# Turned context chunks kept in DRAM between two attentions, with slot-ordered contexts

## The diff under test

The first attention stores each batch's turned slots `T` (512 KB) in DRAM, together with a table of the places of all twelve chunks, slots first. The last chunk is always slot 0. The second attention loads its contexts slot by slot through that table, loads the turned slots instead of turning them, and turns the other eight chunks only. The 92 overlapping columns stand first, and both attentions' scores, exponentials and maxima leave them out.

```diff
 # first attention, DMA queue
+                    def store_turned(b):
+                        sp.wait_ge(ring_free, filled("k", b, KD - 1))
+                        sp.dma_start(turned_dram[b], T[b % 3][:].rearrange("p k w -> p (k w)")).then_inc(t_out[b % 3], 16)
                     for b in range(B):
                         if b >= NCR:
                             sp.wait_ge(pv_done, b - NCR + 1)
                         load_context_parts(b)
...
+                        elif b >= NCR:
+                            store_turned(b - 4)
 # first attention, TensorE
-                            pe.matmul(SP[b % 2][0:S, 0:W], XT[b % 2][:, k, :], T[b % 2][:, k, :], start=k == 0, stop=False)
+                            pe.matmul(SP[b % 2][0:S, SKIP:W], XT[b % 2][:, k, :], T[b % 3][:, k, SKIP:W], start=k == 0, stop=False)
 # first attention, ScalarE
+                            if t + 2 >= 3:
+                                act.wait_ge(t_out[(t + 2) % 3], 16 * ((t + 2) // 3))
...
 # contexts of the second attention
-            sp.dma_start(c[:, 0:MC - 1, :], ctx_mem[b, 0:(MC - 1) * P, :].rearrange("(p c) d -> p c d", c=MC - 1)).then_inc(landed, 16)
-            sp.dma_start(c[0:MT, MC - 1, :], ctx_mem[b, (MC - 1) * P:M, :]).then_inc(landed, 16)
+            rows = [sp.value_load(places[0:1, b * MC + n:b * MC + n + 1], min_val=0, max_val=B * M - P) for n in some]
+            for n, row in zip(some, rows):
+                sp.dma_start(c[:, n, :], context_rows[bass.ds(row, P), :]).then_inc(landed, 16)
 # second attention
+            TURNED = [(k, c0) for k in range(KD) for c0 in range(SLOTS, MC, 4)]
+                    def load_turned(b):
+                        if b:
+                            sp.wait_ge(scores_full, 3 * b)
+                        sp.dma_start(T[:, :, 0:SLOTS * P], turned_dram[b].rearrange("p (k w) -> p k w", k=KD)).then_inc(t_in, 16)
+                    def load(b):
+                        if b >= NCR:
+                            sp.wait_ge(pv_done, b - NCR + 1)
+                        elif b > 2:
+                            sp.wait_ge(xhat, b - 2)
+                        load_slots(sp, PLACES, b, CR[b % NCR], ctx_in[b % NCR])
+                    load_turned(0)
+                    load_places(sp, PLACES, places_in)
+                    for b in range(2, NCR):
+                        load(b)
+                    load_turned(1)
+                    for t in range(B):
+                        if t + 2 < B:
+                            load_turned(t + 2)
+                        if NCR <= t + 4 < B:
+                            load(t + 4)
 # second attention, TensorE
+                        pe.wait_ge(t_in, 16 * (b + 1))
...
-                        for n in range(KD * TG):
+                        for n in range(PARTS):
...
-                            if t + 2 < B:
+                            if t + 2 < B and n < len(TURNED):
                                 turn_context(t + 2, n)
 # experts' stage: the contexts of batches 0 and 1 in twelve steps instead of two
-                        if i in (60, 70):
+                        if 60 <= i < 60 + MC:
```

More of the change, by code:

```diff
@@ L115, in flamingo_kernel @@
         tern_scale = keep("tern_scale", [P, 8])
+        places_dram = nc.dram_tensor("places_dram", (B, MC), I32, kind="Internal").ap()
+        turned_dram = nc.dram_tensor("turned_dram", (B, P, KD * SLOTS * P), F32, kind="Internal").ap()
         picking = whole.enter_context(ExitStack())
@@ L142, in attend_picked @@
             W = SLOTS * P
+            SKIP = MC * P - M
             with ExitStack() as ctx:
@@ L157, in attend_picked @@
                 act_c, iota_c, key = sb("act_c", [B, MC]), sb("iota_c", [B, MC]), sb("key", [B, MC])
-                best, ge, ids = sb("best", [B, 8]), sb("ge", [B, 8]), sb("ids", [B, 8])
+                best, ge, ids = sb("best", [B, 8]), sb("ge", [B, 8]), sb("ids", [B, MC])
+                key_left, best_left, ge_left = sb("key_left", [B, MC]), sb("best_left", [B, 8]), sb("ge_left", [B, 8])
+                start_all, place_all = sb("start_all", [B, MC]), sb("place_all", [B, MC], I32)
                 row_of, bias_of = sb("row_of", [B, 1]), sb("bias_of", [B, 1])
@@ L167, in attend_picked @@
                 XHAT, XT = [sb(f"XHAT{n}", [P, D]) for n in range(2)], [sb(f"XT{n}", [P, KD, S]) for n in range(2)]
-                T = [sb(f"T{n}", [P, KD, W]) for n in range(2)]
+                T = [sb(f"T{n}", [P, KD, W]) for n in range(3)]
                 PR, PT = [sb(f"PR{n}", [P, W]) for n in range(2)], [sb(f"PT{n}", [P, SLOTS, S]) for n in range(2)]
@@ L177, in attend_picked @@
                 long_ready, long_out = sig("long_ready"), sig("long_out")
+                places_ready, places_out = sig("places_ready"), sig("places_out")
+                t_out = [sig(f"t_out{n}") for n in range(3)]
                 place_t, wide_ready, wide_t, scalars = sig("place_t"), sig("wide_ready"), sig("wide_t"), sig("scalars")
@@ L231, in _ @@
                             load_rows(b // 2 + 2)
+                        if b == NCR - 1:
+                            store_turned(0)
+                            store_turned(1)
+                        elif b >= NCR:
+                            store_turned(b - 4)
+                        if b == NCR:
+                            sp.wait_ge(places_ready, 1)
+                            sp.dma_start(places_dram, place_all[:]).then_inc(places_out, 16)
+                    for b in range(B - 4, B):
+                        store_turned(b)
+                    for n in range(3):
+                        sp.wait_ge(t_out[n], 16 * len(range(n, B, 3)))
+                    sp.wait_ge(places_out, 16)
                     sp.wait_ge(long_ready, 1)
@@ L245, in _ @@
                     pool.wait_ge(consts, 6)
+                    for p in PR:
+                        pool.memset(p[:, 0:SKIP], 0.0).then_inc(blank, 1)
                     pool.affine_select(out=ident[:], in_=ident[:], compare_op=ALU.not_equal, fill=1.0, base=0,
@@ L295, in scores @@
                         for k in range(KD):
-                            pe.matmul(SP[b % 2][0:S, 0:W], XT[b % 2][:, k, :], T[b % 2][:, k, :], start=k == 0, stop=False)
-                        pe.matmul(SP[b % 2][0:S, 0:W], pick_row[:, cols(b, S)], picked_bias[:], start=False, stop=True).then_inc(scores_full, 1)
+                            pe.matmul(SP[b % 2][0:S, SKIP:W], XT[b % 2][:, k, :], T[b % 3][:, k, SKIP:W], start=k == 0, stop=False)
+                        pe.matmul(SP[b % 2][0:S, SKIP:W], pick_row[:, cols(b, S)], picked_bias[:, SKIP:W], start=False, stop=True).then_inc(scores_full, 1)
                     def turn_probs(b):
                         pe.wait_ge(probs, b + 1)
+                        if b < 2:
+                            pe.wait_ge(blank, 2)
                         out_ = take_ring("p", b)
@@ L352, in _ @@
                                 act.wait_ge(ring_full, filled("p", t - 1))
-                            act.activation(PR[(t + 1) % 2][0:S, :], SP[(t + 1) % 2][0:S, 0:W], ACT.Exp, bias=neg[0:S, t + 1:t + 2],
+                            act.activation(PR[(t + 1) % 2][0:S, SKIP:W], SP[(t + 1) % 2][0:S, SKIP:W], ACT.Exp, bias=neg[0:S, t + 1:t + 2],
                                            accum_out=total[0:S, t + 1:t + 2]).then_inc(probs, 1)
@@ L401, in _ @@
                     follow(dve.tensor_reduce(act_c[:, MC - 1:MC], mask_u8[:, (MC - 1) * P:M], AX.X, ALU.max))
-                    follow(dve.scalar_tensor_tensor(out=key[:], in0=act_c[:], scalar=32.0, in1=iota_c[:], op0=ALU.mult, op1=ALU.add))
+                    dve.memset(key[:, MC - 1:MC], -1.0)
+                    dve.memset(ids[:, 0:1], float(MC - 1))
+                    follow(dve.scalar_tensor_tensor(out=key[:, 0:MC - 1], in0=act_c[:, 0:MC - 1], scalar=32.0, in1=iota_c[:, 0:MC - 1],
+                                                    op0=ALU.mult, op1=ALU.add))
                     follow(dve.max(best[:], key[:]))
                     follow(dve.tensor_scalar(ge[:], best[:], 32.0, None, ALU.is_ge))
-                    follow(dve.scalar_tensor_tensor(out=ids[:], in0=ge[:], scalar=-32.0, in1=best[:], op0=ALU.mult, op1=ALU.add))
+                    follow(dve.scalar_tensor_tensor(out=ids[:, 1:9], in0=ge[:], scalar=-32.0, in1=best[:], op0=ALU.mult, op1=ALU.add))
                     follow(dve.tensor_scalar(start[:], ids[:, 0:SLOTS], float(P), float(M - P), ALU.mult, ALU.min))
@@ L439, in _, with other_places @@
                     dve.sem_inc(scalars, 1)
+                    def other_places():
+                        follow(dve.match_replace(key_left[:], best[:], key[:], -2.0))
+                        follow(dve.max(best_left[:], key_left[:]))
+                        follow(dve.tensor_scalar(ge_left[:], best_left[:], 32.0, None, ALU.is_ge))
+                        follow(dve.scalar_tensor_tensor(out=ids[:, 9:MC], in0=ge_left[:, 0:MC - 9], scalar=-32.0, in1=best_left[:, 0:MC - 9],
```

(66 more changed lines are left out.)

23 lines of the change are left out of this document (7 added, 16 removed).

## The computation

```python
x = x + tanh(g_xattn[0]) * masked_attention(layernorm(x), c, mask)   # softmax over the unmasked rows of c
x = x + tanh(g_ffn[0])   * experts(layernorm(x))                     # 16 experts, 4 per row, and a shared one
# second attention: the 54 greatest scores of a row are kept
q = layernorm(x) @ W_q.T
s = coef * q @ c.T ; s = where(s < 54th greatest, -inf, s)
x = x + tanh(g_xattn[1]) * (softmax(s) @ c @ W_o.T)
x = x + tanh(g_ffn[1])   * ternary_ffn(layernorm(x))
```

## Baseline

| quantity | value |
|---|---|
| time, median of 3 runs | 1496.9 us (1494.29 to 1498.56) |
| profiled execution: time, span | 1497.02 us, 1495.3 us |
| first attention, 80 to 120 us: PE, DVE, ACT busy of 40 us | 40.00, 21.61, 16.76 us |
| second attention, 1000 to 1050 us: PE, DVE, ACT busy of 50 us | 49.91, 42.70, 29.00 us |
| TensorE clock granted in both stretches, share of full | 1.00 |
| DMA in 80 to 120 us: share, rate | 0.33, 96 GB/s |
| DMA in 1050 to 1100 us: share, rate | 0.35, 117 GB/s |
| second attention, 32 exponentials: first and last start | 804.3, 1300.6 us |

### Its profile

One profiled execution on the slowest core, in us unless ns is written; L12 is line 12 of the kernel. 1 busy time (PEld: TensorE's weight loads), 2 busy tenths in 40 slices (PEclk: granted clock), 3 DMA queues, 4 the chain that ended last, 5 costly groups with the idle time before them and its releaser, 6 DMA issues. The chain is left out here.

```text
span 1495.3 us, 26574 instructions
## 1 busy us (share of the span) xinstructions
PE 1372.4 (92%) x8114; PEld 1102.2 (74%) x8114; DVE 915.1 (61%) x3102; ACT 691.2 (46%) x1477; POOL 406.3 (27%) x422
## 2 busy tenths in 40 slices
PE   4999948999997999999975999999999999869998
PEld 2666638899885777777753787787787787759997
DVE  3555535654552552443317788888888888836665
ACT  2444424445443445444434555655655655325553
POOL 3111024565660000000036444434444421110000
PEclk9999979999998999999978999999999999979999
DMA  5433234343345333443342333333333322000001
GB/s 136 139 101 100 74 104 122 83 114 109 94 148 179 110 110 95 149 149 111 110 138 84 108 108 123 128 107 123 125 110 124 126 96 80 1 2 12 23 23 33
DMA packets 101166, 149.93 MB, mean 100 GB/s; under 512 B 17385, under 2 KB 88666, under 8 KB 96922
## 3 DMA queue, kind: packets, MB, share of 16 engines
q1 hardware_dynamic: 84506, 120.97, 25.7%
q0 software_dynamic: 16512, 27.14, 6.4%
HBM read 111.08 MB, written 36.92 MB: 99 GB/s over the span
## 5 line engine op out<-in xcount | busy, mean ns | idle before, releaser
L1271 POOL DMA_INDIRECT a1c_GY<-rows_y,POS x128 | 146.3, 1143 | 206.3 <-POOLq L2227 169.5
L1361 PE MATMUL a1c_O<-a1c_PT,a1c_CR 128*128 128x100 f32 x1536 | 197.7, 274 | 0.0
L1361 PEld LDWEIGHTS a1c_O<-a1c_PT,a1c_CR 128*128 128x128 f32 x1536 | 186.9, 193 | 0.9 <-ACT a1c_PT L1402 0.9
L1319 PE MATMUL a1c_S<-a1c_T,a1c_Q 128*100 128x482 f32 (+1 forms) x384 | 164.3, 578 | 1.8 <-ACT a1c_Q L1402 1.0
L1402 ACT ACTIVATE a1c_T<-a1c_ring 128x512 f32<-128x512 f32 x192 | 114.0, 597 | 95.2 <-PE a1c_ring L1343 94.5
L2328 PE MATMUL e_GU<-WG,e_XT 128*128 x460 | 156.7, 463 | 0.1
L2484 DVE TENSOR_TENSOR e_HS<-e_HS,e_GU 128x176 f32<-128x176 f32 x115 | 38.8, 338 | 171.0 <-ACT e_HS L2396 171.0
L1283 POOL TENSOR_SCALAR a1c_sure<-a1c_left,a1c_fin,gains 100x1 f32<-100x1 f32 x32 | 61.1, 1911 | 267.5 <-DVE a1c_fin L1553 267.5
L1343 PE MATMUL a1c_ring<-ident,a1c_CR 128*128 128x128 f32 x768 | 118.9, 282 | 14.0 <-ACT a1c_XT L1402 10.6
L1319 PEld LDWEIGHTS a1c_S<-a1c_T,a1c_Q 128*100 128x100 f32 x384 | 62.0, 168 | 79.7 <-issue 78.3
L1814 POOL DMA_INDIRECT rows_x<-m_XROW,POS x96 | 99.3, 1035 | 74.0 <-DVE m_XROW L2116 46.6
(11 more groups left out here) (340 smaller groups left out, 3170.7 us busy)
## 6 DMA issues: line engine op xcount, KB each, us to landing
a1c_CR<-in_ctx_dram SPq DMA_DIRECT2D x32, 1408.0 KB
p_CR<-in_ctx_dram SPq DMA_DIRECT2D x128, 128.0 KB, 2.2
e_XR<-rows_x SPq DMA_DIRECT2D x115, 136.0 KB, 2.1
rows_y<-e_YO SPq DMA_DIRECT2D x115, 128.0 KB, 1.7
a1c_CR<-_ffn_expert_gate_up_dram SPq DMA_DIRECT2D x16, 352.0 KB
out_dram<-XN SPq DMA_DIRECT2D x16, 200.0 KB
a1c_CR<-n_L_ffn_expert_down_dram SPq DMA_DIRECT2D x16, 176.0 KB, 5.1
rows_x<-a1c_CR SPq DMA_DIRECT2D x1, 2176.0 KB, 9.4
```

Source lines behind the costliest of these rows:

```text
L1271: pool.indirect_dma_start(GY[b % FLY][0:S, k, :], None, rows_y, bass.IndirectOffsetOnAxis(POS[0:S, b * TOP_EXPERTS + k:b * TOP_EXPERTS + k ...
L1319: last = pe.matmul(SP[n][0:S, 0:w], Q[:, k, :], T[:, k, c0:c0 + w], start=k == 0, stop=k == KD - 1)
L1361: last = pe.matmul(OB[:, k * S:(k + 1) * S], CR[b % NCR][:, c, k * P:(k + 1) * P], PT[:, c, :], start=c == 0, stop=c == MC - 1)
```

## Timing with the edit

Change in run time: +5.2%.

The changed kernel took 1574.15 us (median of 4 runs, 1572.1 to 1575.27), the kernel before 1495.6 us in the same comparison: a ratio of 1.0521, 95% interval 1.0499 to 1.0544. It is slower by 79 us; the prediction was 1463 us.

What follows compares the result with a forecast made beforehand. The prediction took TensorE to bound both attentions: 1497 - 12 (first attention) - 28 (second attention) + 6 (its later start, table waits and small operations) = 1463 us, range 1449 to 1482 us.

Steps and rivals of the forecast that it cites:

- no other engine or queue takes over: Both attentions: condition under which the work TensorE no longer does should shorten the kernel.
- the table and all small operations: Waits for the table of places and the extra small operations: about 1 us more.
- It fits: Queue traffic: first attention 1.05 MB, 4.4 of a batch's 5.1 us; second 1.9 MB, 8 us, inside the period.
- The strongest way to the other side: Second attention's queue sustains only 117 GB/s, 16.4 us per batch; first attention's stores stall; about 1515 us; slower: chance 0.05.
- VectorE can take up to 15.1 us: Second attention: VectorE waits 2.05 us per batch for scores, so the period can fall from 16.0 to 15.1 us.
- TensorE bounds the second attention.: Second attention: TensorE busy 49.91 of 50 us, so less TensorE work should shorten the kernel.
- The savings: TensorE: first attention 0.39 us per batch, 12 us over 32; second 0.9 us per batch, 27 us plus about 1.
- The start of the second attention, "5 us": Second batch's turned chunks queue behind three contexts of 1.5 MB, some 19 us; loss taken as 5 us.

## Review

### Why the prediction was wrong

**The cause of the loss: the engine that issues the loads.** The step that failed is the prediction's condition that no other engine or queue takes over. It weighed the new traffic by its bytes, found that they fit, and put the instructions that start it at nothing. Each slot that is loaded through the table of places costs SyncE, which issues the loads, 0.58 us to read its row into a register and 0.50 us to issue; a batch of the second attention went from two plain loads to twelve such slots and one load more, 6.9 + 6.3 + 0.5 us of serial work after the buffer is free. The turned slots, last in that row, came up to 2.9 us after TensorE wanted them, in every other batch, and behind 11 of 12 such stops TensorE's granted clock was at its lower level (1.2 GHz) for a while, which cost some 1.8 us more. The same work stretched twelve steps of the experts' stage from 2.49 to 3.77 us, filled the round of the first attention (5.35 us, with one stop of 10.2 us for the table, where the prediction gave the table and all small operations 1 us), and held the second batch's scores back at the start of the second attention. With the places alone read ahead of the wait the kernel took 1528.44 us in place of 1574.15. With all transfers kept and only their issue rearranged (the places read ahead of the wait, the stores issued by ScalarE, the second batch's slots loaded sooner, the early slots spread over more steps) it took 1491.71 us: 82 us less, more than the whole loss of 79. The Trainium skill, in "DMA: Bandwidth & Descriptors", section "Issuing engines are not separate DMA queues", says that issuing from several engines saves only the sequencer's time to start a transfer, usually small beside the transfer. It was not small here: a load of 128 KB took 0.50 us to issue, and 0.58 us before that for its row, where its bytes take 0.56 us at the 235 GB/s or so of the loads before the change. With 32 stores moved to ScalarE's queue and the table's store behind the last load, the first attention became 15 us shorter.

**"It fits", for the bytes.** The prediction had the first attention's doubled traffic fit into a batch (5.1 us by its count; 5.33 us were measured before) and the second attention's into its period. Right: with the issue work rearranged the first attention ran at 210 GB/s and the second at 170 GB/s with TensorE full in both. The amount was too low for the second: 170 GB/s over 14.83 us are 2.5 MB per batch, not 1.9 MB, which it had moved before the change already (117 GB/s over 16.01 us). The strongest way to the other side, a queue that sustains no more than its mean of 117 GB/s and a time of 1515 us, had the direction by luck, for a cause that these rates refute. The Trainium skill's "Perfetto Trace Analysis", section "What "DMA-bound" means", names the issuing engine's sequencer as a limit beside the DMA engines, seen as a solid track of DMA slices. In this trace the issuing engine set the pace, but its track was not solid: behind each wait for a buffer (60.8 us in 14 waits from 860 to 1100 us) came 6.9 us of register reads that count as no slice, and then 6.3 us of DMA issues.

**"VectorE can take up to 15.1 us", the second step that failed.** The prediction took VectorE's wait of 2.05 us per batch for slack. It was a part of a loop: VectorE's maximum releases ScalarE's exponentials, these stand ahead of ScalarE's score copies, and VectorE waits for the copies. That loop took 16.01 us before the change and 16.02 us after the issue work was repaired, whatever TensorE saved. With the exponentials moved behind the copies the period fell to 14.83 us and the kernel took 1460.07 us. That this is near the 1463 us forecast is luck: it needs the new order, which alone takes the kernel before to 1487.93 us. Between those two kernels the change is worth 27.9 us, where 34 were forecast.

**"TensorE bounds the second attention."** Wrong by 0.3 us: it was busy 49.91 of 50 us, but in the kernel before with that new order alone its period was 15.72 us, not 16.01, and the time 1487.93 us. The waits did not show as idle time; 0.22 of the 0.3 us stood at two transposes whose next work started 0.39 us after them in place of 0.17 us.

**The savings.** The size per batch was right for the second attention, 0.9 us forecast and 15.72 - 14.83 = 0.89 us measured once loop and queue were out of the way. For the first, 0.39 us was forecast and 5.33 - 4.99 = 0.34 us measured with the stores on another queue; but its last scores came only 6 us sooner, not 12, since one wait of 4.95 us for a context (1.82 us before) and the low clock behind it took much of the rest.

**The start of the second attention, "5 us".** Too small by half: the first probabilities came 65.9 us after the first gather of the experts' rows, in place of 56.1, so 9.8 us were lost. The place in the queue was right, the cost was issuing the three contexts ahead of it, 32.4 us, where I had counted 19 us of transfer; TensorE stood without work for 23 us.

### What to carry to other kernels

A transfer has a third price beside bytes and latency: the serial time of the engine that starts it, and a row number read from memory into a register can cost more than the issue. Count reads and issues per period, see in which order they stand after the wait that releases them, and read ahead of that wait whatever does not depend on it. And a wait of an engine is slack only if what it waits for does not in turn wait for that engine: follow one period round before you promise the time to another.

### What the runs showed of the hardware that was not expected

Reading one place from SBUF into a register of SyncE took three recorded instructions of 267, 147 and 18 ns (medians), 0.58 us from one to the next; a load of 128 KB with its address in a register is recorded at 333 ns and took 0.50 us in a row of twelve. None of this counts as busy time of an engine in the profile. After 11 of 12 stops of 2 to 3 us in the second attention TensorE's granted clock was at its lower level (1.2 GHz; 0.50 over 3.7 us in one of them), and scores of 5.0 us took 6.5 to 8.1. A stretch in which TensorE is busy 49.91 of 50 us still held 0.3 us in 16 that it did not need.
